# Graph attention with the neighbour index on partitions: masks added to the scores by DMA, and the transposes of the probabilities left out

**Trace summary.** The page is one execution under the profiler, slowest core; times in us unless marked ns, Lnnn a source line. Parts: engine busy times, 40 slices in busy tenths (PEclk is TensorE's granted clock), DMA queues, the critical chain, the costliest instruction groups (busy, mean ns, idle before and its releaser), DMA issues.

```text
span 868.4 us, 15073 instructions
## 1 busy us (share of the span) xinstructions
PE 835.0 (96%) x4822; PEld 713.2 (82%) x4822; DVE 760.0 (88%) x1044; ACT 629.7 (73%) x999; POOL 72.1 (8%) x72
## 2 busy tenths in 40 slices
PE   5999999999999999999999949999999999999996
PEld 4788888887888888888888828888888888888885
DVE  4999999989879888888878999999999999999921
ACT  5788888866565665656565648788888888888883
POOL 0000000000010000000000010111111111111211
PEclk9999999999999999999999979999999999999999
DMA  8999999995887878888886232111211122111100
GB/s 331 416 415 417 416 416 416 410 356 193 291 284 269 314 272 280 270 308 278 281 297 220 72 124 70 49 62 62 62 60 63 61 75 69 60 60 61 36 12 25
DMA packets 59224, 178.81 MB, mean 206 GB/s; under 512 B 4018, under 2 KB 29012, under 8 KB 50996
## 3 DMA queue, kind: packets, MB, share of 16 engines
q1 hardware_dynamic: 56720, 172.11, 53.9%
q0 software_dynamic: 2128, 6.16, 2.3%
q10 hardware_dynamic: 340, 0.08, 0.0%
HBM read 157.37 MB, written 20.97 MB: 205 GB/s over the span
## 4 chain that ended last, share of the span: by engine, by line
PE 93%; DVE 3%; DMA 1%; ACT 1%; issue 1%; POOLq 0%; ACTq 0%; SPq 0%; DVEq 0%
PE ps L482 26%; PE ps L359 20%; PE ps L394 19%; PE ps L506 13%; PE ps L452 12%; DVE work L879 1%; DMA work<-in_adj 1%; PE ps L420 1%; PE ps L415 1%; DVE mask L808 1%; DVE adjT_low L714 1%; DVE split_low L714 0%; PE ps L492 0%; PE ps L377 0%; DMA mask<-mask_dram 0%
## 5 line engine op out<-in xcount | busy, mean ns | idle before, releaser
L482 PE MATMUL ps<-turned,values 128*128 128x256 f32 x1024 | 262.9, 380 | 0.0
L624 ACT ACTIVATE adjT_high<-ps 128x512 fp32r<-128x512 f32 x256 | 152.8, 598 | 121.8 <-PE ps L452 120.2
L714 DVE TENSOR_TENSOR adjT_low<-ps,adjT_high 128x512 fp32r<-128x512 f32 x256 | 170.8, 685 | 40.8 <-ACT adjT_high L624 39.8
L482 PEld LDWEIGHTS ps<-turned,values 128*128 128x128 f32 x1024 | 174.8, 190 | 13.3
L669 ACT ACTIVATE turned<-ps 128x512 f32<-128x512 f32 x256 | 144.4, 592 | 50.6 <-PE ps L506 48.9
L714 DVE TENSOR_TENSOR split_low<-work,split_high 128x1024 fp32r<-128x1024 f32 x128 | 156.2, 1225 | 18.4 <-ACT split_high L549 7.4
L549 ACT ACTIVATE split_high<-work 128x1024 fp32r<-128x1024 f32 x128 | 135.3, 1061 | 35.7 <-PE ps L359 28.4
L452 PEld LDWEIGHTS ps<-ident,work 128*128 128x128 f32 x1024 | 126.5, 140 | 32.6 <-issue 3.7
L452 PE MATMUL ps<-ident,work 128*128 128x128 f32 x1024 | 152.8, 272 | 0.0
L394 PE MATMUL ps<-adjT_high,split_high 128*128 128x512 f32 x256 | 121.5, 475 | 0.6 <-DVE adjT_low L714 0.5
L359 PE MATMUL ps<-split_high,adjT_high 128*128 128x512 f32 x256 | 101.1, 395 | 11.0 <-DVE split_low L714 11.0
(11 more groups left out here) (84 smaller groups left out, 940.5 us busy)
## 6 DMA issues: line engine op xcount, KB each, us to landing
work<-in_adj SPq DMA_DIRECT2D x64, 1024.0 KB, 10.8
work<-in_adj SPq DMA_DIRECT2D x32, 2048.0 KB, 9.2
mask_dram<-mask SPq DMA_DIRECT2D x32, 512.0 KB, 3.3
mask<-mask_dram SPq DMA_DIRECT2D x32, 512.0 KB, 3.3
x_rows<-in_x SPq DMA_DIRECT2D x32, 64.0 KB, 7.9
x_rows<-in_x SPq DMA_DIRECT2D x8, 256.0 KB, 9.5
x_dram<-x_rows POOLq DMA_DIRECT2D x8, 256.0 KB, 2.8
x_rows<-x_dram POOLq DMA_DIRECT2D x16, 128.0 KB, 2.5
```

The source lines that it names most:

```text
L482: mm = nc.tensor.matmul(ps[:, 4 + slot % 2, :PW], values[:, 2 * k + i, :], turned[:, k % 4, i * PW:(i + 1) * PW], start=(k == 0 and i == 0 ...
L624: nc.scalar.activation(adjT_high[:, k % 4, :], ps[:, k % 4, :], ACT.Copy)\
L714: return nc.vector.tensor_tensor(low, whole, high.bitcast(fp32), ALU.subtract)
```

**Starting point.**

| | before |
|---|---|
| time, median of 3 (lowest, highest) | 870.5 us (869.47, 870.85) |
| the profiled execution: its time, its span | 870.12 us, 868.4 us |
| TensorE matmul busy | 835.0 us (96%) |
| VectorE busy | 760.0 us (88%) |
| ScalarE busy | 629.7 us (73%) |
| GpSimd busy | 72.1 us (8%) |
| mean granted TensorE clock | 0.989 |

**Reference program.**

```python
coefs = exp(-evals * t)[:, None]
x = layernorm(x + adj @ (coefs * (adj.T @ x)))      # front stage, then back stage
Wh = x @ W
e_src, e_dst = Wh @ a[:128], Wh @ a[128:]
e = leaky_relu(e_src[:, None] + e_dst[None, :], 0.2)
e = where((adj > 0) | eye(N), e, -9e15)
x = layernorm(x + softmax(e, axis=1) @ Wh)          # attention stage
```

**Change tried.** The attention is turned: neighbours j lie on partitions, rows i on the free axis, in four chunks of 1024 rows. A score tile is then already laid out for the product with the values. The row maximum is replaced by a bound for each row (shift), made from the least masked value of -e_dst over the row's neighbours: VectorE takes a running minimum over 32 tiles of j for each chunk (take_nearest), TensorE turns the result, VectorE reduces it, and TensorE spreads it over the partitions. The row sums come out of the product: the last column of values is one, and the value weights have the last column subtracted. The int8 mask (one for a closed entry, laid out by pair of tiles and by chunk) is made from the turned tiles, the odd ones by GpSimd in two passes, the even ones by ScalarE in one, and written to DRAM in runs of 512 bytes. In the attention it is read twice: into `pens` for the minimum, and by a DMA of GpSimd's queue that converts it and adds it onto the lifted scores. The first 20 tiles of the first chunk use an early shift, and their sum is scaled afterwards. Loops are unrolled.

```diff
@@ GpSimd, back stage and attention
+            def close_mask(g, k):
...
+                nc.gpsimd.tensor_scalar(clipped, adjT_high[:, k % 4, :].bitcast(fp32), TINY, 0.0, ALU.min, ALU.max)\
+                    .then_inc(clipped_made, 1)
+                pool.wait_ge(clipped_made, (g * TILES + k + 1) // 2)
+                nc.gpsimd.tensor_scalar(mask[:, batch % MASKS, first:first + GW], clipped, -1.0 / TINY, 1.0,
+                                        ALU.mult, ALU.add).then_inc(masks_pool, 1)
...
+            def add_mask(c, j):
+                pool.wait_ge(lifted_vector, c * TILES + 2 * j + 2)
+                pool.dma_start(score_pair(j), mask_dram[j, c, :, :, :].rearrange("p i n -> p (i n)"),
+                               accum_op=ALU.add).then_inc(mask_added[j], 16)
...
+            EARLY_ADDS = (11, 13, 17, 21)
+            for g in range(GROUPS):
+                for k in range(1, TILES, 2):
+                    close_mask(g, k)
...
+                    if g == GROUPS - 1 and k in EARLY_ADDS:
+                        masks_written(1)
+                        add_mask(0, EARLY_ADDS.index(k))
+            masks_written(GROUPS - 1)
+            for c in range(CHUNKS):
+                for j in range(len(EARLY_ADDS) if c == 0 else 0, PAIRS):
+                    add_mask(c, j)
@@ TensorE, attention
-                    for i in range(2):
-                        for u in range(PAIR):
-                            m = 2 * k + i
-                            mm = nc.tensor.transpose(ps[:, k % 4, i * PW + u * P:i * PW + (u + 1) * P],
-                                                     row_buffer[slot][u][:, m * P:(m + 1) * P], ident[:, :])
+            def attend(c, t):
+                pe.wait_ge(probs_ready, c * TILES + t + 1)
...
+                for b in range(2):
+                    mm = nc.tensor.matmul(ps[:, bank + b, :], values[:, t, :],
+                                          score_tile(t)[:, b * GW:(b + 1) * GW],
+                                          start=(t in starts), stop=(t in stops))
+                mm.then_inc(probs_used, 1)
@@ ScalarE
+            def close_mask(g, k):
...
+                nc.scalar.activation(mask[:, batch % MASKS, first:first + GW], adjT_high[:, k % 4, :].bitcast(fp32),
+                                     ACT.Relu, bias=1.0, scale=-1.0 / TINY).then_inc(masks_scalar, 1)
+
+            def exponent(c, t):
+
+                act.wait_ge(mask_added[t // 2], 16 * (c + 1))
+                nc.scalar.activation(score_tile(t), score_tile(t), ACT.Exp, bias=bias_dst[:, t:t + 1], scale=-SCALE)\
+                    .then_inc(probs_ready, 1)
@@ VectorE
+            def lift(c, t):
+
+                if c > 0:
+                    dve.wait_ge(probs_used, (c - 1) * TILES + t + 1)
...
+                nc.vector.scalar_tensor_tensor(
+                    halves(score_tile(t)), halves(slope_src[:, c * CHUNK:(c + 1) * CHUNK]), slope_dst[:, t:t + 1],
+                    first_shift if early else shift, ALU.min, ALU.add).then_inc(lifted_vector, 1)
...
+            def take_nearest(n, i):
...
+                pen, here = pens[:, n % PENS, i, :], minus_dst[:, 2 * j + i:2 * j + i + 1]
+                rows = nearest[:, c * CHUNK:(c + 1) * CHUNK]
+                if c < JOINED:
+                    taken = nc.vector.scalar_tensor_tensor(rows, pen, here, rows, ALU.add, ALU.min)
...
+            LATE_STEPS = {1: tuple(range(16)) + tuple(range(22, 28)), 2: tuple(range(10))}
+            for c in range(1, CHUNKS):
+                finish = iter(())
+                for t in range(TILES):
+                    lift(c, t)
...
+                    if t in LATE_STEPS.get(c, ()):
+                        take_both(n)
+                        n += 1
```

More of the change, by code:

```diff
@@ L99, in build @@
         filtered = late_rows[:, 3, :].rearrange("p (k c) -> p k c", c=C)
+        with ExitStack() as masks:
+            mask = masks.enter_context(nc.sbuf_tensor("mask", [P, MASKS, N], int8))
+        shift_rows = sb("shift_rows", [P, 2, 2, GW])
         turned = sb("turned", [P, 4, GW])
@@ L143, in build @@
         mean_var = sb("mean_var", [P, G, 2])
[L144 to L151, removed]
+        minus_mean, var, rstd = (sb(n, [P, 2, G]) for n in ("minus_mean", "var", "rstd"))
+        half = sb("half", [P, G])
+        minus_dst = sb("minus_dst", [P, TILES])
+        slope_dst = sb("slope_dst", [P, TILES])
+        bias_dst = sb("bias_dst", [P, TILES])
+        least = sb("least", [P, 2 * G])
+        one_over_sum = sb("one_over_sum", [P, G])
         ps = ctx.enter_context(nc.psum_tensor("ps", [P, BANKS, 512], fp32))
         ROWS_BANK, PROJ_BANK = 6, 7
+        shift = ps[:, 4:6, :]
         weights_in = sem("weights_in")
@@ L177, in build @@
         pieces_used = sem("pieces_used")
-        mask_made = [sem(f"mask_made{s}") for s in range(MASKS)]
+        clipped_made = sem("clipped_made")
+        masks_pool = sem("masks_pool")
+        masks_scalar = sem("masks_scalar")
+        diagonal_open = sem("diagonal_open")
         mask_out = [sem(f"mask_out{s}") for s in range(MASKS)]
@@ L190, in build @@
         xg_in = sem("xg_in")
+        x1_in = [sem(f"x1_in{i}") for i in range(2)]
         rows_added = sem("rows_added")
@@ L257, in _ @@
             load_x(0)
-            def pass_group(g, first):
+            n = 0
+            for g in range(GROUPS):
+                here = len(BACK_TASKS.get(g, ()))
                 for s in range(SLOTS):
                     sp.wait_ge(adjT_psum, g * TILES + (s + 1) * KP)
-                    nc.sync.nop().then_inc(seen_sync, 1)
+                    if g + 1 < GROUPS:
+                        load_piece(g + 1, s)
                     write_mask(g, s)
-                    load_piece(g + 1, s)
-                    if s == 1 and not first:
+                    if s == 0 and here:
+                        masks_written(g - 1)
+                    for _ in range(min(2, here - 2 * s)):
+                        load_pens(n)
+                        n += 1
+                    if s == 1 and g > 0:
@@ L267, in pass_group @@
                         sp.wait_ge(x1_ready, g)
-                        nc.sync.nop().then_inc(seen_sync, 1)
+                        sp.dma_start(rows_of_group(x1_dram, g - 1), x1_rows[:, :, :]).then_inc(x1_out, 16)
                         load_x(g)
[L271 to L278, removed]
@@ L301, in _ @@
+            load_x1(1)
+            n = load_many_pens(5)
+            write_rows(0)
+            load_x1(2)
+            n = load_many_pens(5)
+            write_rows(1)
+            load_x1(3)
+            n = load_many_pens(len(LATE_TASKS[2]))
+            for i in range(2, GROUPS):
+                write_rows(i)
+                if i + 2 < GROUPS:
+                    load_x1(i + 2)
+            sp.wait_ge(y_out, 16 * GROUPS)
         @block.gpsimd
@@ L338, in _ @@
[L338 to L345, removed]
+            pool.wait_ge(own_gpsimd, 2)
+            nc.gpsimd.affine_select(out=ident[:, :], in_=ident[:, :], compare_op=ALU.not_equal, fill=1.0,
+                                    base=0, pattern=[[-1, P]], channel_multiplier=1).then_inc(ident_made, 1)
@@ new lines, in open_diagonal @@
+            def open_diagonal(g):
+                batch = g * SLOTS + g // 2
+                pool.wait_ge(masks_pool, (batch + 1) * (KP // 2))
+                pool.wait_ge(masks_scalar, (batch + 1) * (KP // 2))
+                for u in range(G):
+                    first = (g % 2 * G + u) * GW + u * P
+                    block = mask[:, batch % MASKS, first:first + P]
+                    opened = nc.gpsimd.affine_select(out=block, in_=block, compare_op=ALU.not_equal, fill=0.0,
+                                                     base=0, pattern=[[-1, P]], channel_multiplier=1)
+                opened.then_inc(diagonal_open, 1)
@@ new lines, in turn_rows, with project_src @@
+            def turn_rows(g):
+                pe.wait_ge(x1_ready, g + 1)
+                for u in range(G):
+                    mm = nc.tensor.transpose(ps[:, ROWS_BANK, u * P:(u + 1) * P], x1_rows[:, u, :], ident[:, :])
+                mm.then_inc(x1T_psum, 1)
+            def project_src(g):
+                pe.wait_ge(setup_done, 1)
+                pe.wait_ge(x1T_ready, g + 1)
+                if g > 0:
+                    pe.wait_ge(dst_ready, g)
+                nc.tensor.matmul(ps[:, PROJ_BANK, :], src_weights[:, :], x1T[:, :],
+                                 start=True, stop=True).then_inc(src_psum, 1)
@@ L446, in back_group @@
                         pe.wait_ge(adj_in[s], g * 16 + 16 * (GROUPS + 1))
-                    if first and k < LEAD + 1:
+                    if g == 0 and k < LEAD + 1:
                         pe.wait_ge(filtered_made, k + 1)
@@ L516, in _ @@
-            pe.wait_ge(values_ready, GROUPS - 1)
-            for n in range(RING):
-                attend_pair(n, n, first=(n == 0), second=(n == 1))
-            with pe.Fori(1, PAIRS // RING) as j:
```

(203 more changed lines are left out.)

726 lines of the change are left out of this document (381 added, 345 removed).

**Outcome.** The edit cost 9.1% of the run time.

The changed kernel takes 950.15 us (median of 3, 945.16 to 953.29) where the kernel before takes 870.5: the ratio is 1.0911, with a 95% interval from 1.0834 to 1.0988. The profiled execution took 945.16 us and its span is 943.4 us, 75 us more than before.

What follows compares the result with a forecast made beforehand. The prediction took VectorE to bound the attention's first three chunks and TensorE the last: 500 us before the attention + 240 + 55 + 42 (latency 12, final-shift wait 10, tail 20) = 837 us, range 800 to 895.

Steps and rivals of the forecast that it cites:

- 8 lifts and 42 minima would hide in the back stage: Back stage, up to 500 us: these VectorE passes, estimated at 1.18 us each, take the mask pass's place without lengthening it.
- VectorE as the limit of the first three chunks: Attention's first three chunks: VectorE sets the pace, about 240 us, with 206 lifts and minima (243 us) left behind the back stage.
- the wait at the final shift: First chunk of the attention: it waits 10 us for its final shift.
- 12 us of latency: Attention: 12 us of latency through DMA and exponent, added once.
- The last chunk and the tail: End of the attention: no minima, so TensorE paces the last chunk, 55 us; then 20 us of tail.
- the unknown price: Accumulating DMAs in the attention: estimated 5 us per 1 MB, 300 us for 60 adds, about level with VectorE.
- The rival named in the prediction: Accumulating, converting DMAs cost more: at 6 us each, 360 us plus 30 of tail, ending about 890; slower overall had chance 0.25.
- GpSimd's mask passes and 512-byte writes: Back stage: GpSimd's mask half or the 512-byte mask writes could stretch it; no size given.
- The transposes' removal: TensorE after 500 us: 1024 transposes of probability tiles go; of some 347 us busy, two thirds, about 225, stay.

**Why the prediction was wrong.**

The forecast was 837 us, faster, within 800 to 895; measured were 950 us, slower.

**The main cause.** The minima that replace the row maximum cost 139 us: with all 128 of them and their 64 loads left out, the kernel took 810.78 us (one run) in place of 950.15, and would be faster than before. Further runs split this in three. Some 39 us by the medians, 36 by the traces, are waits in the back stage: with only the loads of mask tiles for its 42 minima left out, and all passes kept, the kernel took 911.16 us. 7 to 9 us come with the loads in the attention (902.01 us with all 64 loads left out). 91 us are VectorE's own passes, nearly all of them the 86 behind the back stage: at 1.28 us each these make 110 us, and some 20 of them are hidden in the third chunk. The forecast had counted these passes, at 101 us; what it had not counted, beyond 10 us, are waits. Against its terms the back stage ended 48 us late, the first three chunks took 41 us more and the last with its tail 17.5 more: 106 us, from 837 to the 943 us of the profiled span.

**The failed step: that 8 lifts and 42 minima would hide in the back stage where the mask pass was.** The forecast let the attention begin at 500 us; the back stage ended at 547.9. The reckoning was of busy time, and by busy time it was right: VectorE was busy 28 to 36 us in the five groups of 44 to 50 us before the last, less than the 39 us of a group without minima, and with only the loads left out the stage ended at 512.2 us, 2.5 us later than with no minima at all (509.7). But each minimum needs a tile that comes back from DRAM. These loads took 6.4 us at the median to land, the first was issued 2.8 us before VectorE came to its minimum, and VectorE waits in program order, with the splits that TensorE needs behind the wait. TensorE's ring of four turned tiles covered about 1 us of such a wait: it ran dry eight times up to 520 us, 25 us in total, and its granted clock was 0.93 to 0.96 in these groups against 1.00 in the group without minima. The last 9 us of the delay (509.7 against 500.8) are there without any minima, in the last two groups, which carry the first shift, the early lifts and the first adds; no run parts these. This step is the largest miss but not the whole: with these loads left out the kernel was still slower than before, and outside the range.

**VectorE as the limit of the first three chunks: right for its work, wrong for its waits.** The forecast was 240 us plus 10 for the wait at the final shift; the three chunks took 291 us. VectorE was busy 244 of them, close to the 240. A lift measured 1.27 us and a minimum 1.28, not the 1.18 estimated from half a 2048-wide lift, 17 us over the 174 passes of these chunks, but its other work there was smaller than forecast. The mis-sized term is the waiting: 47 us in place of 10, of which 32 in the first chunk, 10 in the second and 5 in the third. In the first chunk five waits make 30 us (3.7, 9.8, 7.6, 6.0 and 2.8 us): for the last group's turned sum, its values, the minima spread by TensorE, the early sum, the next spread minima. With all accumulating DMAs left out VectorE stood idle 11.5 us in that chunk, so most of this hangs on the adds, which the forecast counted only once, as 12 us of latency.

**The last chunk and the tail: 55 + 20 + 12 forecast, 104.5 measured.** The forecast took the last chunk as TensorE's time for 32 tiles, from VectorE's first lift on. The trace has 179 records of these products in that stretch, four to a tile, so 45 tiles: in the second and third chunk TensorE stops after the 18th tile for the minimum of the next chunk, which VectorE finds only after its 31st lift, and so starts the last stretch 13 tiles behind. Two output writes of 19 us beside the adds stopped ScalarE 10.8 and 11.0 us on top (the first of these stops ends 2.5 us into the stretch); with the output of the first six row groups left out the stretch took 92.4 us, and 92.2 without any add.

**The accumulating DMAs: the unknown price was not the risk.** The estimate was 5 us for 1 MB. With the queue full, ScalarE's exponents of a pair of tiles came every 3.95 us, less than that. The rival named in the prediction, adds dearer than that, gave the right side for a wrong reason: with all adds left out the kernel still took 903.85 us (one run), 34 us more than the kernel before. The 46 us that the adds do cost are for the most part 21 us in the first chunk and 12 in the last.

**GpSimd's mask passes and 512-byte writes**, named as another risk, cost nothing where it can be seen alone: the group of the back stage that has them and no minima took 39 us, as before the change. **The transposes' removal** was right: TensorE is busy 58 us less. In the attention it is busy 272 us where it was busy 347; the forecast let 225 stay (two thirds of 347 are 231), and the granted clock was only 0.73 to 0.93 there. What the removal gives showed only with the minima left out, 59 us under the time before.

**What to carry to other kernels.**

An engine's idle share tells whether a pass fits, not whether its operand will be there: a small pass put between the steps of a pipeline needs its data landed before the pipeline reaches it, or the wait is the pipeline's; here a ring of four tiles hid about 1 us of waits of 2.4 to 5.9 us. No run issued these loads earlier, so how much of the 36 to 39 us that would give back stays open. When one cost is taken off two engines at their limit, count what each gets back; here VectorE lost a pass that added the mask and took the maximum, and got a minimum over as many elements. And a small write that an in-order engine stands at is slow beside a deep queue of large transfers: 19 us here for 256 KB, and 12 us of the kernel.

**What the runs showed of the hardware that was not expected.**

Where int8 mask tiles are converted and added onto 128x2048 f32 (1 MB) by DMA without a break, one such add ended every 3.95 us, while the DMA engines moved 285 GB/s in all at a share of 1.05 as counted (stretch of the changed kernel: busy us and instructions of TensorE, its weight loads, VectorE, ScalarE and GpSimd, then granted clock, DMA share, GB/s):

```profile
843.00:900.00 57.00, 56.24 (x134) 25.31 (x135) 38.81 (x59) 38.50 (x46) 15.19 (x17) 0.97 1.05 285
```

With the queue that deep, an add took 12.4 or 16.1 us to land at the median in the last stretch, by the ring that it went to, and a plain write of 256 KB 19 us; two such writes after the adds took 2.3 us.

GpSimd's 128x512 passes took 0.60 to 0.62 us in 217 of 256 cases and up to 1.72 us in others. Of the 39 longer ones 33 overlap a lift or a minimum, as here (timeline of the changed kernel); so do 28 of the short ones:

```profile
515.00 1.27 DVE L975 SCALAR_TENSOR_TENSOR late_rows<-slope_src,slope_dst,turned 128x1024 f32<-128x1024 f32 x1
515.04 1.72 POOL L408 TENSOR_SCALAR mask<-turned 128x512 int8<-128x512 f32 x1
516.20 1.63 DVE L1018 SCALAR_TENSOR_TENSOR nearest<-pens,minus_dst,nearest 128x1024 f32<-128x1024 int8 x1
```

The minimum is stretched too: 1.40 us on average in the back stage of the run without its loads there, beside GpSimd's passes (half of them took 1.28 us or less there), 1.28 us behind it. The Trainium skill, "SBUF — State Buffer", section "Who interferes with whom", says that a VectorE instruction with two inputs in SBUF contends with a GpSimd instruction that reads SBUF; these rows agree with it. No run here took GpSimd's passes away, so what they cost the whole kernel was not measured; the 39 us of the second group bound it in the stretch without minima.
